# Mixture of experts in a language-model tower: token weights fetched as repeated float32 rows by DMA, in place of a bfloat16 selection matmul

**Trace summary.** The page is one execution under the profiler, slowest core; times in us unless marked ns, Lnnn a source line. Parts: engine busy times, 40 slices in busy tenths (PEclk is TensorE's granted clock), DMA queues, the critical chain, the costliest instruction groups (busy, mean ns, idle before and its releaser), DMA issues. The chain is left out here.

```text
span 1625.3 us, 30697 instructions
## 1 busy us (share of the span) xinstructions
PE 1179.2 (73%) x6943; PEld 723.2 (44%) x6948; DVE 1319.6 (81%) x7002; ACT 708.6 (44%) x1884; POOL 887.6 (55%) x1502
## 2 busy tenths in 40 slices
PE   4679986678777877879777777777777775555442
PEld 2134432233332322324667667666667674233221
DVE  4644465699998998975788888888888886899996
ACT  3522276655556456422533333333333333444431
POOL 1000001599898998974365656656566562344444
PEclk9879998679889898889555555555555556566655
DMA  3012121000000000007300000000000000000000
GB/s 94 7 30 68 49 60 31 10 0 1 1 0 0 1 1 0 1 16 137 40 0 6 3 3 6 0 6 0 6 6 0 6 0 7 2 4 6 6 6 7
DMA packets 75384, 25.60 MB, mean 16 GB/s; under 512 B 56916, under 2 KB 72775, under 8 KB 75111
## 3 DMA queue, kind: packets, MB, share of 16 engines
q1 hardware_dynamic: 75318, 24.93, 7.0%
HBM read 20.47 MB, written 4.19 MB: 15 GB/s over the span
## 5 line engine op out<-in xcount | busy, mean ns | idle before, releaser
L2605 DVE TENSOR_TENSOR_SCAN ls_st<-ls_a,ls_carry,ls_b_ps 128x512 f32<-128x512 f32 x192 | 233.9, 1256 | 27.2 <-ACT ls_a L2518 27.2
L2418 POOL TENSOR_TENSOR ls_qs<-ls_st,ls_qq 128x1024 f32<-128x1024 f32 x96 | 225.7, 2361 | 34.4 <-DVE ls_st L2605 19.4
L1985 ACT ACTIVATE tc_wb<-tc_state_ps 128x34 f32<-128x34 f32 x257 | 51.4, 200 | 323.8 <-PE tc_state_ps L1973 323.1
L2457 PE MATMUL ls_y_ps<-ls_qs,top_ident 128*128 128x512 f32 x384 | 186.6, 633 | 6.8 <-POOL ls_qs L2418 6.8
L2405 POOL TENSOR_TENSOR ls_a<-ls_sig,ls_nk 128x1024 f32<-128x1024 f32 x72 | 169.5, 2354 | 9.6 <-ACT ls_nk L2503 9.6
L2518 ACT ACTIVATE ls_a<-ls_a 128x1024 f32<-128x1024 f32 x96 | 100.9, 1055 | 160.9 <-POOL ls_a L2405 126.8
L1973 PE MATMUL tc_state_ps<-l1t_grad,l1t_up 128*64 128x17 f32 x1024 | 164.2, 268 | 0.0
L1973 PEld LDWEIGHTS tc_state_ps<-l1t_grad,l1t_up 128*64 128x64 f32 x1024 | 153.7, 227 | 0.0
L1961 PE MATMUL tc_p_ps<-tc_wb,l1t_ab 128*64 128x17 f32 x512 | 93.3, 263 | 75.5 <-DVE tc_wb L2061 72.5
L1821 POOL COPY l1t_raw<-l1t_kT 128x32 f32 (+1 forms) x65 | 13.7, 211 | 216.7 <-PE tc_state_ps L1973 216.7
L2457 PEld LDWEIGHTS ls_y_ps<-ls_qs,top_ident 128*128 128x128 f32 x384 | 80.6, 212 | 114.6 <-issue 98.4
(11 more groups left out here) (449 smaller groups left out, 3551.3 us busy)
## 6 DMA issues: line engine op xcount, KB each, us to landing
l_moe_w<-in_moe_w SPq DMA_DIRECT2D x34, 192.0 KB, 2.3
turned_scratch<-l1t_token SPq DMA_DIRECT2D x8, 256.0 KB, 3.6
l1t_rows<-turned_scratch SPq DMA_DIRECT2D x8, 256.0 KB, 5.4
emb_ids_i<-in_ids SPq DMA_DIRECT2D x1, 1024.0 KB, 5.1
l1t_raw<-in_cos SPq DMA_DIRECT2D x4, 256.0 KB, 3.6
l1t_tokens<-in_sin SPq DMA_DIRECT2D x4, 256.0 KB, 4.7
hidden_scratch<-l1t_zbar SPq DMA_DIRECT2D x8, 128.0 KB, 3.2
l1t_tokens<-hidden_scratch SPq DMA_DIRECT2D x8, 128.0 KB, 2.1
```

The costliest lines, as they stand in the source:

```text
L2418: nc.gpsimd.tensor_tensor(qs[n % QS][:], st[n % ST][:], qq[:, 2 * p:2 * p + 2, :], ALU.mult).then_inc(S["qs_ready"], 1)
L2457: mm = nc.tensor.matmul(y_ps[:], ident[:], qs[n % QS][:, j, :], start=False, stop=(p == PAIRS_N - 1 and j == 1))
L2605: V.tensor_tensor_scan(st[n % ST][:, j, :], a_[p][:, j, :], b_ps[:, j, :], carry[:, k % NT, 2 * p + j:2 * p + j + 1], ALU.mult, ALU.add).t ...
```

**Old kernel.**

| what | value |
|---|---|
| median of 3 runs | 1627.68 us (1625.26 to 1628.14) |
| the profiled execution: its own time, its span | 1627.09 us, 1625.3 us |
| busy share of the span: PE, DVE, ACT, POOL | 73%, 81%, 44%, 55% |
| the experts block in the trace | 95.45 us (first weight load) to 201.09 us (end of its last copy) |
| weights of one item: size, median from issue to landing | 192 KB, 2.3 us |
| the token ids, one row repeated over 128 partitions by one DMA: size, issue to landing | 1024 KB, 5.1 us |
| four weight fetches issued back to back: time on the SyncE queue | 1.85 us |
| granted TensorE clock, 108 to 150 us and 150 to 199 us | 1.00, 1.00 |
| TensorE busy, 108 to 150 us and 150 to 199 us | 41.89 us of 42, 48.87 us of 49 |

**Task.**

```python
# router: 64 experts, top 6, softmax weights over the chosen six
score = xl @ w_gate.T                            # 512 x 64
comb[t, e] = exp(score[t, e] - max) / sum over the chosen six   # 0 for the others
# experts of width 64, and a shared expert of width 256
out = (silu(xl @ w_sg.T) * (xl @ w_su.T)) @ w_sd.T
for e in range(64):
    hidden = silu(xl @ w1[e].T) * (xl @ w3[e].T)     # 512 x 64
    out += (hidden * comb[:, e:e+1]) @ w2[e]
```

**Change tried.** The router now keeps the transposed weights as one float32 tile `comb` (64 experts x 512 tokens) and drops the split into two bfloat16 pieces, with the masks that it used. The experts block writes `comb` once to a scratch in DRAM. For each routed item two DMAs then each read one 2 KB row of it back, repeated over 64 partitions, into one of four `share` buffers; VectorE multiplies by that tile instead of by PSUM. The selection matmuls, the `pick` tile and its expansion on GpSimd, the PSUM tile `cb` and two small constant loads go.

```diff
--- before.py
+++ after.py
@@ -658,7 +658,7 @@
 TT = T // D
 
 
-def router(nc, w_gate, row_masks, loaded, ident, xn, comb_a, comb_b):
+def router(nc, w_gate, loaded, ident, xn, comb):
 
     TT = NP // D
     with Scope(nc, "rt") as s:
@@ -666,18 +666,14 @@
         left = s.sb("left", [D, TT, EXPERTS])
         chosen = s.sb("chosen", [D, TT, EXPERTS])
         weight = s.sb("weight", [D, TT, EXPERTS])
-        twice = s.sb("twice", [D, TT, 2, EXPERTS])
+        scaled = s.sb("scaled", [D, TT, EXPERTS])
         top = s.sb("top", [D, TT, 8])
         best = s.sb("best", [D, TT, 1])
         total = s.sb("total", [D, TT])
-        rest = s.sb("rest", [D, NP])
-        rest2 = s.sb("rest2", [D, NP])
-        part = s.sb("part", [D, NP], BF16)
         score_ps = s.ps("score", [D, TT, EXPERTS])
-        comb_ps = s.ps("comb", [D, CH])
+        comb_ps = s.ps("comb", [EXPERTS, CH])
         S = {n: s.sem(n) for n in ("scores_ready stored top_ready cut left_ready shifted exp_ready "
-                                   "chosen_ready masked total_ready inverse_ready weight_ready turned part_ready "
-                                   "rest_ready a_ready rest2_ready b_ready").split()}
+                                   "chosen_ready masked total_ready inverse_ready weight_ready turned comb_ready").split()}
         wide = lambda ap: ap.broadcast_to([D, TT, EXPERTS])
         with nc.Block() as block:
             @block.gpsimd
@@ -686,25 +682,21 @@
 
             @block.tensor
             def _(pe):
-                pe.wait_ge(loaded, 32)
+                pe.wait_ge(loaded, 16)
                 for t in range(TT):
                     mm = nc.tensor.matmul(score_ps[:, t, :], xn[:, t * D:(t + 1) * D], w_gate[:],
                                           start=(t == 0), stop=(t == TT - 1), skip_group_check=True)
                 mm.then_inc(S["scores_ready"], 1)
-                pe.wait_ge(S["weight_ready"], 2)
+                pe.wait_ge(S["weight_ready"], 1)
                 for t in range(TT):
-                    nc.tensor.transpose(comb_ps[:, t * D:(t + 1) * D],
-                                        twice[:, t, :, :].rearrange("p a e -> p (a e)"),
-                                        ident[:]).then_inc(S["turned"], 1)
+                    nc.tensor.transpose(comb_ps[:, t * D:(t + 1) * D], scaled[:, t, :], ident[:]).then_inc(S["turned"], 1)
 
             @block.scalar
             def _(act):
                 act.wait_ge(S["shifted"], 1)
                 nc.scalar.activation(weight[:], weight[:], ACT.Exp).then_inc(S["exp_ready"], 1)
                 act.wait_ge(S["turned"], TT)
-                nc.scalar.activation(part[:], comb_ps[:], ACT.Copy).then_inc(S["part_ready"], 1)
-                act.wait_ge(S["rest_ready"], 1)
-                nc.scalar.activation(comb_a[:], rest[:], ACT.Copy).then_inc(S["a_ready"], 1)
+                nc.scalar.activation(comb[:], comb_ps[:], ACT.Copy).then_inc(S["comb_ready"], 1)
 
             @block.vector
             def _(dve):
@@ -732,19 +724,7 @@
                 dve.wait_ge(S["total_ready"], 1)
                 nc.vector.reciprocal(total[:], total[:]).then_inc(S["inverse_ready"], 1)
                 dve.wait_ge(S["inverse_ready"], 1)
-                for a in range(2):
-                    nc.vector.tensor_tensor(twice[:, :, a, :], left[:], wide(total[:].unsqueeze(2)),
-                                            ALU.mult).then_inc(S["weight_ready"], 1)
-                dve.wait_ge(S["part_ready"], 1)
-                nc.vector.scalar_tensor_tensor(out=rest[:], in0=part[:], scalar=row_masks[:, 0:1],
-                                               in1=comb_ps[:], op0=ALU.mult,
-                                               op1=ALU.add).then_inc(S["rest_ready"], 1)
-                dve.wait_ge(S["a_ready"], 1)
-                nc.vector.tensor_tensor(rest2[:], rest[:], comb_a[:],
-                                        ALU.subtract).then_inc(S["rest2_ready"], 1)
-                dve.wait_ge(S["rest2_ready"], 1)
-                nc.vector.tensor_scalar(comb_b[:], rest2[:], row_masks[:, 1:2], None,
-                                        ALU.mult).then_inc(S["b_ready"], 1)
+                nc.vector.tensor_tensor(scaled[:], left[:], wide(total[:].unsqueeze(2)), ALU.mult).then_inc(S["weight_ready"], 1)
 
 
 WB = 4
@@ -754,31 +734,38 @@
     sp.dma_start(w[n % WB][:].rearrange("p b d -> p (b d)"), dram["moe_w"][n * D:(n + 1) * D, :]).then_inc(w_loaded[n % WB], 16)
 
 
-def experts(nc, dram, w, w_loaded, ident, ident_loaded, xn, out, comb_a, comb_b):
+def experts(nc, dram, w, w_loaded, xn, out, comb, comb_rows):
 
     ITEMS = 2 + PAIRS
     with Scope(nc, "moe") as s:
-        pick = s.sb("pick", [D, EXPERTS * INTER], BF16)
+        share = [s.sb(f"share{b}", [D, NP]) for b in range(WB)]
+        share_loaded = [s.sem(f"share{b}_loaded") for b in range(WB)]
         gate = s.sb("gate", [D, 2, NP])
         gated = s.sb("gated", [D, 2, NP])
         hidden = s.sb("hidden", [D, 2, NP])
-        x1_ps, x3_ps, cb_ps = s.ps("x1", [D, 2, CH]), s.ps("x3", [D, 2, CH]), s.ps("cb", [D, 2, CH])
+        x1_ps, x3_ps = s.ps("x1", [D, 2, CH]), s.ps("x3", [D, 2, CH])
         out_ps = s.ps("out", [D, CH])
-        S = {n: s.sem(n) for n in ("pick_ready x1_ready x3_ready cb_ready gate_ready gated_ready hidden_ready "
-                                   "out_done stored").split()}
+        S = {n: s.sem(n) for n in ("comb_written x1_ready x3_ready gate_ready gated_ready hidden_ready out_done stored").split()}
         with nc.Block() as block:
             @block.sync
             def _(sp):
+                def fetch_share(n):
+                    for x in range(2):
+                        sp.dma_start(share[n % WB][x * INTER:(x + 1) * INTER, :],
+                                     comb_rows[2 * (n - 2) + x, :].partition_broadcast(INTER)).then_inc(share_loaded[n % WB], 16)
+
+                sp.dma_start(comb_rows, comb[:]).then_inc(S["comb_written"], 16)
+                sp.wait_ge(S["comb_written"], 16)
+                for n in range(2, WB):
+                    fetch_share(n)
                 for n in range(WB, ITEMS):
                     sp.wait_ge(S["out_done"], n - WB + 1)
                     fetch_expert(sp, dram, w, w_loaded, n)
+                    fetch_share(n)
 
             @block.gpsimd
             def _(pool):
                 clear_ended(pool)
-                pool.wait_ge(ident_loaded, 16)
-                nc.gpsimd.tensor_copy(pick[:].rearrange("p (e i) -> p e i", i=INTER),
-                                      ident[:].unsqueeze(2).broadcast_to([D, EXPERTS, INTER])).then_inc(S["pick_ready"], 1)
 
             @block.tensor
             def _(pe):
@@ -792,15 +779,6 @@
                         pe.wait_ge(S["gated_ready"], n - 1)
                     nc.tensor.matmul(x3_ps[:, b, :], wt[:, 1, :], xn[:], start=True, stop=True).then_inc(S["x3_ready"], 1)
 
-                def spread_weights(n):
-                    if n == 2:
-                        pe.wait_ge(S["pick_ready"], 1)
-                    if n >= 4:
-                        pe.wait_ge(S["hidden_ready"], n - 1)
-                    sel = pick[:, (n - 2) * D:(n - 1) * D]
-                    nc.tensor.matmul(cb_ps[:, n % 2, :], sel, comb_a[:], start=True, stop=False)
-                    nc.tensor.matmul(cb_ps[:, n % 2, :], sel, comb_b[:], start=False, stop=True).then_inc(S["cb_ready"], 1)
-
                 def down(n):
                     pe.wait_ge(S["hidden_ready"], n + 1)
                     nc.tensor.matmul(out_ps[:], w[n % WB][:, 2, :], hidden[:, n % 2, :], start=(n == 0),
@@ -808,8 +786,6 @@
 
                 for n in range(ITEMS):
                     up(n)
-                    if n >= 2:
-                        spread_weights(n)
                     if n:
                         down(n - 1)
                 down(ITEMS - 1)
@@ -837,8 +813,8 @@
                         continue
                     nc.vector.tensor_tensor(gated[:, b, :], gate[:, b, :], x3_ps[:, b, :], ALU.mult).then_inc(S["gated_ready"], 1)
                     dve.wait_ge(S["gated_ready"], n + 1)
-                    dve.wait_ge(S["cb_ready"], n - 1)
-                    nc.vector.tensor_tensor(hidden[:, b, :], gated[:, b, :], cb_ps[:, b, :], ALU.mult).then_inc(S["hidden_ready"], 1)
+                    dve.wait_ge(share_loaded[n % WB], 32 * (n // WB + (1 if n % WB >= 2 else 0)))
+                    nc.vector.tensor_tensor(hidden[:, b, :], gated[:, b, :], share[n % WB][:], ALU.mult).then_inc(S["hidden_ready"], 1)
                 dve.wait_ge(S["out_done"], ITEMS)
                 nc.vector.tensor_copy(out[:], out_ps[:]).then_inc(S["stored"], 1)
 
@@ -851,13 +827,7 @@
     shared = np.stack([np.stack([sg[i * D:(i + 1) * D].T, su[i * D:(i + 1) * D].T, sd[:, i * D:(i + 1) * D].T], 1)
                        for i in range(2)])
     packed = np.concatenate([shared, routed]).reshape((2 + PAIRS) * D, 3 * D)
```

(24 more changed lines are left out.)

**After the run.** New time over old: 0.9901, so faster.

| kernel | median | range | ratio to before, 95% interval |
|---|---|---|---|
| before | 1626.56 us (4 runs) | 1625.26 to 1628.14 us | |
| changed | 1609.99 us (4 runs) | 1606.52 to 1615.16 us | 0.9901, 0.9878 to 0.9924 |

The change makes the kernel 1.0% faster, by 16.6 us between the medians. The profiled execution of the changed kernel took 1606.52 us, with a span of 1604.7 us, and so lies 20.6 us under the span of before.

What follows compares the result with a forecast made beforehand. TensorE was taken to bound the experts block; 13.3 us from 31 items and 3.1 us from the router sum to 16.4 us, so 1611.3 us, between 1607 and 1622 us.

Steps and rivals of the forecast that it cites:

- TensorE bounds the block, and each item loses 0.43 us: Experts block: TensorE is busy throughout, and removing two selection matmuls cuts each item from 3.01 to about 2.58 us.
- Only 31 of the 32 items count, 13.3 us: Experts block: the last item has no TensorE work left to wait behind, so 31 x 0.43 = 13.3 us.
- The router gets 3.1 us shorter: Router's end: last ScalarE copy 2.7 us earlier and one VectorE multiply less, about 0.4 us; 3.1 us together.
- The first shares hide behind the two shared items: Start of experts block: writing weights to DRAM and reading the first back hides behind the two shared items.
- The transfers keep up, at an estimated share of 0.63: Routed items' DMAs: 192 KB of weights and 256 KB of shares in 2.58 us, a share of about 0.63.
- The forecast's 174 GB/s: Routed items' DMAs: rate needed for weights and shares in 2.58 us, against 66 GB/s at a share of 0.24.
- The danger that was named: Routed items' DMAs: repeated 2 KB row reads with weights limited to 130 GB/s, about 1639 us; slower was given 0.10.
- the sum: Whole kernel: block's 13.3 us plus router's 3.1 us, 16.4 us of gain, so 1611.3 us.
- the two terms of the sum: Experts block: 13.3 us from selection matmuls taken off TensorE; router: 3.1 us from its shorter end.

**Why the prediction was right.**

The main cause of the measured gain is the time that two bfloat16 selection matmuls held on TensorE, the engine that set the pace of the experts block. Put back alone, with operands of zeros and nobody waiting for them, they cost 13.4 us (1623.16 us against 1609.72 us on the same chip) and brought the item from 2.58 us back to 3.01 us. The change took them away from 32 items. The rest of the forecast gain, 3.1 us, is the shorter end of the router.

1. *TensorE bounds the block, and each item loses 0.43 us.* Right. The item went from 3.01 to 2.58 us, with TensorE busy for 42.00 of 42 us afterwards. The Trainium skill's page "TensorE: Matmul & The Clock Gate", section "Wait — 56ns, not 53.3ns?", gives 215.7 ns from start to start for back-to-back matmuls of 512 columns at the full clock. The trace agrees: two of them held 0.43 us.
2. *Only 31 of the 32 items count, 13.3 us.* Right. In the last item the load of the down product's weights waits for VectorE either way, 1.1 us before and 1.5 us after, so the two matmuls that stood ahead of it cost nothing there. From the first routed item's gate multiply (104.57 us before, 99.71 us after) to the end of the block went 96.52 us before and 83.15 us after, which is 13.4 us less.
3. *The router gets 3.1 us shorter.* Right. From its last multiply to the first weight load of the block went 5.54 us before and 2.44 us after. With the old end of the router put back into the changed kernel it was 5.54 us again. That kernel as a whole took 5.6 us longer, so the size of 3.1 us rests on the traces; what was left of the whole gain with the slots put back, 2.7 us by the medians, is near it.
4. *The first shares hide behind the two shared items.* Right. The write of the weights to DRAM was issued at 91.29 us and the first share fetches from 93.60 us; the first multiply by a share ran at 100.43 us without a wait for a DMA.
5. *The transfers keep up, at an estimated share of 0.63.* Right in its outcome: the share was 0.59 at 179 GB/s, and no multiply waited for a share. (The forecast's 174 GB/s counts a KB as 1,000 bytes; with 1,024 it is 178 GB/s.) But the estimate seems to make the room larger than it is. With three rows fetched into each share in place of one, the engines were busy all the time at only about 230 GB/s, an item took 4.20 us, and the kernel 1663.41 us. As an estimate, at that rate the changed kernel's transfers need about 77% of an item; with its own rows the limit was not measured. The danger that was named, repeated reads limited to 130 GB/s, was not there.

The medians differ by 16.6 us, the sum said 16.4 us. Runs of the changed kernel spread from 1606.52 to 1615.16 us, so agreement to 0.2 us is luck; what the runs support is the two terms of the sum.

The profiled span fell by 20.6 us, 4.2 us more than the sum. Of the span, 13.4 us are the slots and 3.1 us the router. Another 0.7 us lie in the first two items of the block, where the passes reached their full pace sooner: the last pair of passes that was slower than 1.02 us started 3.5 us after the block's first matmul (94.89 us, 1.29 us long), and 5.3 us after it in the kernel before (100.74 us, 1.16 us long). Outside the block, 1.0 us came in the attention ahead of it, 1.6 us between the block and the next loads, and 1.1 us between the starts of the scan and the chain behind it; after that the changed kernel took 0.3 us more. In the 1.6 us stands the product that spreads the block's output over the tokens: its eight passes of line 562 took 5.32 us before, in part at half the clock (granted 0.65 from 203.5 to 208.3 us), and 3.70 us after, at full clock.

In a second execution of the changed kernel the attention gave 0.9 us and the stretch between block and loads 1.6 us again, but the scan started 2.6 us later than in the first. So none of these pieces is credited to the change. Whether that product keeps its clock because of the change stays open: with the old end of the router put back into the changed kernel it ran at half the clock, and with three rows in each share, where the router is the new one, too (granted 0.52); with the slots put back it ran at full clock.

**What to carry to other kernels.**

Where one engine is busy for all of a stretch, work it out by the distance between starts. Here each slot that was taken off it came back in full in every item but the last, and the other engines and the DMAs had time left in the shortened item. Moving a broadcast from a matmul to a DMA paid on such terms, and also took the two-piece split out of the serial end of the stage before. The room on the DMA engines should not be read in proportion from their busy share: tripled shares saturated them at 230 GB/s where proportion (179 GB/s at a share of 0.59) had promised 303 GB/s.

**What the runs showed of the hardware.**

- The DMA engines' bytes for each unit of busy time were not constant: 179 GB/s at a share of 0.59 with 1.5 and 2 KB rows, and about 230 GB/s at a share of 1.03 with 1.5 and 6 KB rows. The Trainium skill's page "DMA: Bandwidth & Descriptors", section "Specifications", gives about 358 GB/s as the limit of HBM for one core. The stream of repeated 6 KB rows with weights, at about 230 GB/s, stayed well below it; which of the repetition, the single queue or something else held it was not tried.
- With three rows in each share and the DMA engines busy throughout (share 1.03), the fetch of 192 KB of weights went from 2.5 to 9.9 us to landing. So TensorE waited 40.5 us in all for weights (28 waits), though only the transfers for VectorE had grown.
- The first matmuls of the block ran at half the full clock (granted 0.50, or 1.2 GHz, from 95.49 to 100.70 us before and from 91.35 to 94.80 us after), and in every profile the first two passes took 2.05 us, against 1.02 us later on. The last slow pair started 3.5 us after the first matmul in the changed kernel, where TensorE had stood idle for 0.93 us ahead of the block, and 5.3 us after it in the kernel before, with 3.65 us idle ahead. The idle time ahead alone does not set that moment: with the old end of the router put back into the changed kernel TensorE also stood idle for 3.65 us, and the last slow pair started 3.5 us after the first matmul (98.57 us, after 95.02 us).
